# Low parts of the FFN product on GpSimd, and the first maxima of layer 1 turned in two halves

## The edit

In the FFN steps, the low part of the hidden product (`h_lo`, 128x512) is subtracted by GpSimd, where VectorE did it; GpSimd does it last in each step, behind the low parts of the next weights.

In layer 1 the items begin with the 8 short rows of pair 0 (128 to 512 columns), then come its 8 long rows (640 to 1024 columns). The maxima of the short rows are split and turned by themselves behind the first long row, those of the long rows behind the last one. The first three steps of pair 0's score tiles of the first 512 columns stand among the long rows and the rows of pair 1. The base product is gathered in one bank of PSUM, copied out by ScalarE and added by GpSimd, where VectorE added it; all of it stands behind item 14. The long items take two pairs of banks in turn. The first two slots are sorted by ScalarE, where GpSimd did it. The last rotation and its low and high part come while score tiles run. The order of the projections and the places of `sums1`, `output1` and the gates are changed too.

```diff
 
-    seq = []
-    for p in range(PAIRS):
+    seq = [("row", 0, e, t) for t in range(TPC) for e in range(2)]
+    large = [("row", 0, e, t) for t in range(TPC, TT) for e in range(2)]
+    seq += large[:1] + [("turn", 0, 0, None)] + large[1:]
+    for p in range(1, PAIRS):
         rows = [("row", p, e, t) for t in range(TPC) for e, t in ((0, t + TPC), (1, t), (1, t + TPC), (0, t))]
-        ahead = 2
-        seq += rows[:ahead] + ([("turn", p - 1, None, None)] if p else []) + rows[ahead:]
+        ahead = 0 if p == 1 else 3
+        seq += rows[:ahead] + [("turn", p - 1, 1 if p == 1 else None, None)] + rows[ahead:]
     return seq + [("turn", PAIRS - 1, None, None)]
 
 
 ITEMS1 = items1()
...
+ROWS_BEHIND = (3, 4, 5, 6, 7, 8, 9, 10, 11, 13, 14, 16, 17, 19, 20, 21, 23, 24, 26, 27, 29, 30)
+TURNS_BEHIND = {1: 10, 2: 21, 3: 32}
+EARLY_STEPS = 3
+SCORES_BEHIND = {13: 0, 15: 2, 16: 4}
...
+        steps = [(kt, c) for kt in range(TT) for c in range(kt // TPC, NCH)]
+        if p == 0:
+            early = [(kt, 0) for kt in range(EARLY_STEPS)]
+            steps = early + [step for step in steps if step not in early]
+        seq += [(p, kt, c, e) for kt, c in steps for e in range(2)]
...
-NORM1_AT = {69: 0, 73: 1, 91: 2}
-OUT1_AT = {73: 0, 79: 1}
-GATE_STEPS, GATES_FROM = 10, 59
-H_BEHIND = {2: 0, 4: 1}
-BASE_BEHIND = {1: 3, 5: 4, 8: 5, 11: 6, 14: 7}
-V1_BEHIND = {17: 0, 19: 1, 21: 2}
-V1_AT = {3: 3}
-TOP_BEHIND = 12
+INVERT1_AT = {50: 0, 68: 1, 90: 2}
+SUMS1_AT = {62: 0, 69: 1, 91: 2}
+NORM1_AT = {66: 0, 69: 1, 91: 2}
+OUT1_AT = {67: 0, 75: 1}
+GATE_STEPS, GATES_FROM = 10, 68
+H_BEHIND = {1: 0, 5: 1}
+V1_BEHIND = {8: 0, 10: 1, 11: 2, 12: 3}
+BASE_BEHIND = {14: (0,), 15: (1,), 16: (2, 3), 18: (4,), 19: (5,), 20: (6,), 21: (7,)}
+TOP_BEHIND = 18
+LAST_ROPE_AT, LAST_HIGH_AT, LAST_LOW_AT, LAST_STORE_AT, LAST_LOAD_AT = 13, 15, 17, 18, 22
...
                     gu_low(s + 2)
                 if s + 1 < STEPS:
                     dn_low(s + 1)
+                w = width_f(s % FT)
+                pool.wait_ge(h_hi_done, s + 1)
+                if s >= 2:
+                    pool.wait_ge(down_done, TPC * (s - 1))
+                low(h_lo[s % 2][0:w, :], hid[0][0:w, :], h_hi[s % 2][0:w, :], h_done)
...
-                dve.wait_ge(h_hi_done, s + 1)
-                dve.tensor_tensor(h_lo[s % 2][0:w, :], hid[0][0:w, :], h_hi[s % 2][0:w, :].bitcast(F32), ALU.subtract).then_inc(h_done, 1)
...
             pool.wait_ge(own_packed, 2 * KC)
-            for n in range(NG):
-                if n:
-                    pool.wait_ge(q_sorted, n)
-                pool.wait_ge(slot_in1[n], 16 * (2 if n < 2 else 4))
-                r = half1(n)
-                src = q_stage[n // 2 % Q_STAGES][r:r + HALF, :].rearrange("r (h t j) -> r t h j", h=HG, j=SQ)
-                pool.tensor_copy(q_slot1[n // 2][r:r + HALF, :].bitcast(F32R).rearrange("r (t h j) -> r t h j", h=HG, j=SQ), src).then_inc(q_sorted, 1)
+            for n in range(SORTED_BY_ACT, NG):
+                pool.wait_ge(q_sorted, n)
+                pool.wait_ge(slot_in1[n], 16 * 4)
+                sort_q1(pool.tensor_copy, n).then_inc(q_sorted, 1)
 
             pool.wait_ge(q_sorted, NG)
             pool.wait_ge(biaso1_in, 16)
+            pool.wait_ge(own_in, 16 * TT)
             for o in range(OT):
-                pool.wait_ge(own_done, o + 1)
+                pool.wait_ge(base_out, o + 1)
+                pool.tensor_tensor(own[:, o, :], own[:, o, :], res[:, o, :], ALU.add).then_inc(own_biased, 1)
+            for o in range(OT):
+                pool.wait_ge(own_biased, OT + o)
...
+            def base_copy(o):
+
+                act.wait_ge(base_done, o + 1)
+                act.activation(res[:, o, :], bank(7), ACT.Copy).then_inc(base_out, 1)
...
                 act.activation(slot_prob1(p, kt, e)[:, cols], scores_bank1(at)[:, cols.start % CH:CH], ACT.Exp, scale=SCALE).then_inc(p1_ready, 1)
-                if at == S_RING1 - 1:
+                if at == 1:
                     projected1(len(PJ) - 1)
+                if at == 2 * EARLY_STEPS - 1:
+                    base_copy(0)
+                    max_half1(act, 1, 1)
+                    base_copy(1)
+                    act.wait_ge(gap_done, 1)
+                    act.activation(egap, gap, ACT.Exp).then_inc(gap_done, 1)
+                if at == LAST_HIGH_AT:
+                    high1(len(ROPE) - 1)
...
+            def halve_some(c, made):
+
+                top = maxes[0].rearrange("p (e c t) -> p e c t", e=2, c=NCH)[:, :, c, :]
+                some = split_half(c).rearrange("p (e s t) -> p e s t", e=2, s=MROWS)
+                hi, lo = some[:, :, 0, :], some[:, :, 1, :]
                 dve.tensor_scalar(hi, top, -1.0, None, ALU.mult).then_inc(halved, 1)
                 dve.wait_ge(halved, made + 1)
                 dve.scalar_tensor_tensor(lo, top, -1.0, hi.bitcast(F32), ALU.mult, ALU.subtract).then_inc(halved, 1)
...
-            for i in range(len(ROPE)):
+            for i in range(ROPE_EARLY):
                 rope(i)
-                if i > NCH + 1:
-                    lower1(i - 1)
-                if i <= NCH:
+                if i < ROPE_EARLY - 1:
                     lower1(i)
-            lower1(len(ROPE) - 1)
...
-            def add_own(o):
-                dve.wait_ge(base_done, o + 1)
-                if o == 0:
-                    dve.wait_ge(own_in, 16 * TT)
-                dve.tensor_tensor(own[:, o, :], own[:, o, :], bank(o), ALU.add).then_inc(own_done, 1)
+                dve.tensor_tensor(oT1[:, k, :], oT1[:, k, :], sums_bank1(k)[:, 0:OWN], ALU.mult).then_inc(on1_ready, 1)
 
             for j in range(AHEAD1):
                 item1(j)
+                if j == TURN1_AT[(0, 1)]:
+                    lower1(ROPE_EARLY - 1)
                 if j == TOP_BEHIND:
                     top_two()
-                if j == TURN1_AT[0]:
-                    for o in range(OT):
-                        add_own(o)
             for at in range(len(TILES1)):
                 for j in items1_behind(at):
...
             def base(i):
 
                 o, k = divmod(i, KC)
-                if i == KC:
-                    pe.wait_ge(pj_done, PJ.index(("h", 0)) + 1)
-                last = pe.matmul(bank(o), own_tile(k, o), w_base[k], start=k == 0, stop=k == KC - 1)
+                if i == 0:
+                    pe.wait_ge(pj_done, len(PJ))
+                    pe.wait_ge(base_in, 16 * KC)
+                elif k == 0:
+                    pe.wait_ge(base_out, o)
+                last = pe.matmul(bank(7), own_tile(k, o), w_base[k], start=k == 0, stop=k == KC - 1)
                 if k == KC - 1:
...
-                if at >= S_RING1:
+                if at < 2:
+                    pe.wait_ge(pj_done, len(PJ) - 1)
+                elif at < 2 * EARLY_STEPS:
+                    pe.wait_ge(p1_ready, at - 1)
+                elif at >= 2 * EARLY_STEPS + 2:
                     pe.wait_ge(p1_ready, at - S_RING1 + 1)
-                elif at == 2:
-                    pe.wait_ge(own_done, OT)
+                else:
+                    pe.wait_ge(item1_done, SPARE_FREE)
 
             def scores1(at):
 
                 p, kt, c, _ = TILES1[at]
-                if at % PAIR_TILES == 0:
-                    pe.wait_ge(m_in1[p % 2], (p // 2 + 1) * 16 * 2)
+                if at == 0:
+                    pe.wait_ge(m_in1[0], 16 * 2)
+                elif at == 2 * EARLY_STEPS or p and at % PAIR_TILES == 0:
+                    pe.wait_ge(m_in1[p % 2], m_count1(p))
                 if at == 0:
                     pe.wait_ge(tables1, 4)
...
                 item1(j)
                 if j in H_BEHIND:
                     project1(PJ.index(("h", H_BEHIND[j])))
-                if j in BASE_BEHIND:
-                    base(BASE_BEHIND[j])
                 if j in V1_BEHIND:
                     second_v1(V1_BEHIND[j])
-            pe.wait_ge(item1_done, SPARE_FREE)
-            for at in range(len(TILES1)):
+                if j in SCORES_BEHIND:
+                    scores1(SCORES_BEHIND[j])
+                for i in BASE_BEHIND.get(j, ()):
+                    base(i)
+            for at in range(2 * EARLY_STEPS, len(TILES1)):
                 if at % 2 == 0:
                     scores1(at)
-                if at in V1_AT:
```

More of the change, by code:

```diff
@@ L168 @@
 PART_FROM, PART_STEP = 494, 5
-BASE_EARLY = 3
 PJ_EARLY = 1
@@ L219, with rows_of_turn @@
 P_RING1 = 6
[L220 to L225, removed]
-def tiles1():
-    return [(p, kt, c, e) for p in range(PAIRS) for kt in range(TT) for c in range(kt // TPC, NCH) for e in range(2)]
+TURNS1 = [item[1:3] for item in ITEMS1 if item[0] == "turn"]
+TURN1_AT = {item[1:3]: j for j, item in enumerate(ITEMS1) if item[0] == "turn"}
+def rows_of_turn(key):
+    p, c = key
+    return [j for j, item in enumerate(ITEMS1) if item[:2] == ("row", p) and (c is None or item[3] // TPC == c)]
+SPLIT_BEFORE = {max(rows_of_turn(key)) + 1: key for key in TURNS1}
```

(142 more changed lines are left out.)

41 lines of the change are left out of this document (17 added, 24 removed).

## The program it belongs to

```python
xn = layernorm(x)
x = x + mqa(xn, 32 heads of 16, one k/v head, no mask) @ Wo + bo      # layer 0 attention
      + (silu(xn @ Wg.T) * (xn @ Wu.T)) @ Wd.T                        # layer 0 FFN, 1376 wide
xn = layernorm(x)
q, k = rope(xn @ Wq), rope(xn @ Wk)                                   # 32 heads, 8 k/v heads
p = softmax(where(causal, q @ k.T / 4, -inf))                         # layer 1 attention
x = x + (p @ (xn @ Wv)) @ Wo
      + xn @ W_base.T + b_base + lora(top 2 of 8 experts, rank 16)    # layer 1 FFN
```

## The kernel as it stood

| | |
|---|---|
| time, median of 3 runs | 721.98 us (717.88 to 722.17) |
| time of the profiled execution | 719.14 us |
| its span, slowest core (core 1) | 717.3 us |
| spans of the 8 cores | 708.1 to 717.3 us |
| TensorE matmul busy | 686.4 us (96%) |
| VectorE busy | 511.7 us (71%) |
| ScalarE busy | 407.5 us (57%) |
| GpSimd busy | 164.3 us (23%) |
| chain that ended last | PE 86%, DVE 6%, issue 3% |

### Its profile

The page is one execution under the profiler, slowest core; times in us unless marked ns, Lnnn a source line. Parts: engine busy times, 40 slices in busy tenths (PEclk is TensorE's granted clock), DMA queues, the critical chain, the costliest instruction groups (busy, mean ns, idle before and its releaser), DMA issues.

```text
span 717.3 us, 11356 instructions; the slowest of 8 cores (708.1 to 717.3 us)
## 1 busy us (share of the span) xinstructions
PE 686.4 (96%) x4152; PEld 408.3 (57%) x4152; DVE 511.7 (71%) x942; ACT 407.5 (57%) x772; POOL 164.3 (23%) x163
## 2 busy tenths in 40 slices
PE   6999899999999999999999999999999989899997
PEld 5778777877777875434343433434354457465453
DVE  6523577788778887899899999899932087867622
ACT  2563312222312215999999999999965532155533
POOL 4245424234324252400000000630320121220000
PEclk9999999999999999999999999999999999989679
DMA  8556664444553531500000001201000054410000
GB/s 220 147 170 153 140 141 94 97 102 107 127 126 95 148 75 55 194 10 9 10 10 10 9 10 32 50 9 27 25 25 1 1 161 134 121 41 12 9 5 35
DMA packets 53691, 52.86 MB, mean 74 GB/s; under 512 B 10068, under 2 KB 37316, under 8 KB 53636
## 3 DMA queue, kind: packets, MB, share of 16 engines
q1 hardware_dynamic: 53378, 51.77, 28.4%
q10 hardware_dynamic: 258, 0.37, 0.2%
HBM read 41.63 MB, written 7.06 MB: 68 GB/s over the span
## 4 chain that ended last, share of the span: by engine, by line
PE 86%; DVE 6%; issue 3%; ACT 2%; DMA 2%; POOL 0%; SPq 0%; DVEq 0%; ACTq 0%; POOLq 0%
PE ps L1836 17%; PE ps L1756 15%; PE ps L1558 10%; PE ps L1559 9%; PE ps L1560 9%; PE ps L1669 5%; PE ps L1675 4%; PE ps L1898 3%; PE ps L1943 3%; PE ps L1921 2%; DMA buffer<-in_wgu 2%; PE ps L1791 1%; PE ps L1997 1%; PE ps L1821 1%; DVE buffer L1308 1%
## 5 line engine op out<-in xcount | busy, mean ns | idle before, releaser
L1308 DVE TENSOR_REDUCE buffer<-ps 128x1 f32<-128x512 f32 x512 | 331.4, 686 | 57.9 <-PE ps L1669 36.9
L1132 ACT ACTIVATE buffer<-ps 128x512 f32<-128x512 f32 x512 | 265.1, 604 | 29.8 <-PE ps L1756 24.7
L1756 PE MATMUL ps<-buffer 64*128 64x512 f32 x512 | 143.8, 432 | 1.1 <-ACT buffer L1132 1.1
L871 POOL TENSOR_TENSOR buffer<-buffer 128x512 fp32r<-128x512 f32 (+4 forms) x60 | 104.1, 1750 | 161.3 <-ACT buffer L1009 136.9
L1756 PEld LDWEIGHTS ps<-buffer 64*128 64x128 f32 x512 | 71.3, 184 | 117.3 <-ACT buffer L1132 97.0
L1558 PE MATMUL ps<-buffer 128*128 128x512 f32 (+2 forms) x336 | 133.1, 396 | 4.2 <-DVE buffer L1247 2.1
L1836 PE MATMUL ps<-buffer 128*17 128x512 f32 x1024 | 134.8, 598 | 0.9 <-ACT buffer L1118 0.7
L1559 PE MATMUL ps<-buffer 128*128 128x512 f32 (+2 forms) x336 | 131.1, 390 | 0.0
L1560 PE MATMUL ps<-buffer 128*128 128x512 f32 (+2 forms) x336 | 131.0, 390 | 0.0
L1675 PE MATMUL ps<-buffer 64*128 64x512 f32 x332 | 120.7, 433 | 0.0
L1669 PE MATMUL ps<-buffer 128*128 128x512 f32 x180 | 71.6, 398 | 5.1 <-DVE buffer L1308 5.1
(11 more groups left out here) (153 smaller groups left out, 538.5 us busy)
## 6 DMA issues: line engine op xcount, KB each, us to landing
buffer<-in_wgu SPq DMA_DIRECT2D x40, 256.0 KB, 5.1
buffer<-qparts SPq DMA_DIRECT2D x72, 128.0 KB, 5.3
buffer<-in_wdn SPq DMA_DIRECT2D x20, 256.0 KB, 3.0
qparts<-buffer SPq DMA_DIRECT2D x16, 256.0 KB
buffer<-in_x SPq DMA_DIRECT2D x8, 256.0 KB, 5.5
buffer<-buffer SPq DMA_DIRECT2D x59, 32.0 KB, 2.5
buffer<-inverse SPq DMA_DIRECT2D x56, 32.0 KB, 1.8
buffer<-kparts SPq DMA_DIRECT2D x12, 128.0 KB, 3.8
```

The source lines that it names most:

```text
L871: pool.tensor_tensor(raw_lo, raw, hi.bitcast(F32), ALU.subtract).then_inc(done, 1)
L1132: act.activation(prob[at % P_RING], bank(score_bank(at)), ACT.Exp, scale=SCALE).then_inc(p_ready, 1)
L1308: dve.tensor_reduce((other if h[1] else maxes)[b % 2][:, u:u + 1], src, AX_X, ALU.max).then_inc(item_done, 1)
L1756: pe.matmul(bank(score_bank(at)), k_slot[r:r + HALF, kt * P:(kt + 1) * P].bitcast(F32R), q_slot[n][r:r + HALF, c, h % 2, :].bitcast(F32R), ...
```

## Measured

Run time went up by 1.6%.

The changed kernel took 732.46 us (median of 4 executions, 726.17 to 736.90) beside 722.08 us for the kernel before: the ratio is 1.0162 with a 95% interval of 1.0121 to 1.0202, so it is slower by 1.2 to 2.0%. The profiled execution took 731.55 us, its slowest core spanned 729.8 us.

The account below looks back on a forecast made before the run. TensorE was taken to set the end almost everywhere the change acts. About 3 us of idle time, 5 of clock and 1 in the FFN, less about 0.5 for the extra turn, gave 8.5 us: 722 to 713.5 us, range 705 to 721.

Parts of the forecast that it names:

- with a denser stretch the clock should mostly hold: Start of layer 1: filling the gap at 615 to 625 us should mostly stop the clock's fall behind it, 5 us.
- the thin stretch of 615 to 625 us: Start of layer 1: TensorE busy 6.68 of 10 us, waiting for VectorE's maxima of long rows; 3.3 us lost.
- The fall in the old gap: Right behind 615 to 625 us: clock falls to 0.92, 0.50 and 0.55, costing 5.1 us of full-speed work.
- The 3 us of idle time that were to come back: Layer 1: early turning of short rows' maxima lets score tiles and base products fill TensorE's gaps, about 3 us.
- the rows' own waits for the maxima: Layer 1: TensorE's waits for VectorE's maxima, 3.6 us in the whole layer, should mostly go.
- The 1 us forecast for the low part in the FFN: FFN: moving it takes 0.98 us off VectorE in each of 22 steps; only TensorE's waits return, about 1 us.
- The counter-case: FFN: GpSimd's late low part makes TensorE wait 0.7 us in each of 22 steps, 729 us; held unlikely.
- a slower kernel: Whole kernel: chance 0.05, beside 0.53 for faster by over 1% and 0.42 for within 1%.
- The clock falling elsewhere: Whole kernel: a smaller gain because the clock falls in another place, 718 us; called more likely than the 729 us case.

## Review

### Why the prediction was wrong

**Main cause.** In the changed kernel the start of layer 1 keeps TensorE's granted clock at 0.50 for much longer. Over all cores and executions the kernel before lost 13.3 us of a 712.3 us span to the clock (span times one minus the granted clock), the changed kernel 24.1 us of 721.9; on the slowest core, which is the time, it was 16.2 and 34.7 us. What is left when the clock loss is taken off fell by 1.4 us on the mean core. So the work did get a little shorter, and the clock took back far more. With the layer 1 part of the change alone the loss was all there (1.0228 times the time before). In the profiled execution of the kernel before TensorE's clock read 0.50 for 3 to 14 us from 614 to 626 us on, for 10 us near 680 us, and on three cores for 3 to 14 us more near 660 us; in the changed kernel it fell at 630 to 639 us on all eight cores, for 31 us on six, 58 us on the slowest, and 31 and then 38 us on the core with almost the same span.

**The step that failed: "with a denser stretch the clock should mostly hold", worth 5 us.** The forecast took the fall of the clock behind the thin stretch of 615 to 625 us as won once that stretch was filled. The change made one stretch denser (615 to 625 us, 3.3 us idle before, 1.6 us after on the slowest core) and another thin. It spent all its filling work, the rest of v and the base product, by about 630 us, and its early score tiles put off the first values until tile 11. Between 630 and 640 us TensorE of the slowest core was idle for 2.6 of 10 us in three waits of 0.8 to 1.0 us for VectorE's maxima. I had read the old gap and not asked what would stand in the place of the work that was moved there. With three idle-filling matmuls of 1.1 us put in the new gap the fall left that place on all eight cores and came with the next thin stretch, at 642 to 648 us, and the mean clock loss went from 24.1 to 15.9 us in the five fastest executions and 18.9 us over the eight below 745 us; with three base products moved into the gap and nothing added it went to 20.7 us. In the kernel before, four such matmuls in its own gap removed the fall of 615 to 635 us on all cores. So the place of the fall follows the thin stretch. But none of these brought the time back: the two kernels with the new gap filled took 1.0120 and 1.0112 times the time before, with intervals that overlap the 1.0121 to 1.0202 of the change, and over those eight executions the first has a median of 732.3 us. The Trainium skill, "TensorE: Matmul & The Clock Gate", section "A second HAM failure mode: psum-queue depth-cycling", tells of a kernel whose frequent short idles between groups of matmuls, while it cycled through banks of PSUM, made the clock go back and forth. The trace here agrees that short waits can stand ahead of a fall: on core 1 of the changed kernel it was two of 0.82 us. The clock does not go back and forth there but stays at 0.50 for 31 us.

**The clock as a gain was mis-sized too.** The fall in the old gap was priced at 5.1 us. With four matmuls put in that gap of the kernel before the fall was gone, the mean core gained 0.9 us and the kernel nothing (ratio 1.0009, 0.9975 to 1.0043): the clock loss went down by 3.2 us and what is left of the span went up by 2.2 us.

**The 3 us of idle time that were to come back came back in part.** On the slowest cores the transposes that turn the maxima waited 4.1 us before and 0.5 us after. But the rows' own waits for the maxima, forecast mostly to go, went from 3.6 to 4.7 us, and a wait of 1.6 us for a bank was new. The span less the clock loss fell by 1.4 us in all on the mean core.

**The 1 us forecast for the low part in the FFN is too small to be seen.** With the low part moved alone the kernel took 0.999 of the time before (0.9969 to 1.0012), which holds nothing as well as 1 us. The counter-case, GpSimd making TensorE wait 0.7 us a step, did not come: GpSimd still idles 110 of 210 us there, and one such subtraction took 1.29 us there against 0.97 us on VectorE. The 1.8 us that the counter-case took for GpSimd's other subtractions was a mean over shapes: in the kernel before 2.40 us for 128x1024 and 1.42 us for 128x512. The Trainium skill, "GPSIMD Engine Reference", section "Engine selection", calls a product or sum of two inputs about twice as slow on GpSimd; this shape in float32 measured 1.33 times.

**The forecast gave a slower kernel a chance of 0.05.** The trace of the kernel before showed two to four falls of the clock on each core in layer 1, and I counted them only as something to win. "The clock falling elsewhere" was named, but at 718 us, as if a fall could only move and not grow.

**What stays open** is the length. In the changed kernel the fall lasts 31 us on most cores and up to 58 us; the later falls, in the three kernels with the gap filled, lasted 10 to 17 us on 14 cores, 20 to 31 us on three and 44 to 58 us on six, and one core had none. With two matmuls put inside the fall, so that on seven cores TensorE did not wait in it behind its first 1.2 us, it still lasted 31 us on those seven. Nor does a thin stretch bring a fall each time: behind the thinner stretch that the changed kernel still has near 615 us three cores fell and five did not. Two cores running the same order fell at the same time, 641 us, and one rose after 14 us and the other after 55 us. No run here tells what decides between them. Filling the later gaps as well, with a fourth matmul and four score tiles computed three times over, did not bring the time back either (728.07 us).

### What to carry to other kernels

Before work is moved into a gap, write down what stands where it is taken from: here the old gap lost 1.7 us of its idle time, the new one had 2.6 us, and the clock fell behind it for longer. Where the time is that of the slowest of eight cores, split each core's span into span times clock and the remainder, for every execution and not for the profiled core alone; that showed in one line that the work had become shorter and the kernel slower. Give a stage whose clock already falls a real chance to get worse.

### What the runs showed of the hardware

TensorE at 0.50 stayed there for 58 us on the slowest core of the changed kernel while its matmul time was 85 to 100% of every 5 us; half of that is 29 us of clock, behind three waits of under 1 us each. Which core gets the long fall changes between executions: the slowest core of the changed kernel was 2, 5, 3 and 3. In the kernel with the most filling work one core of the chip ended after 707.1 us at a clock of 0.997 and another after 730.3 us at 0.953, in one execution of one program. Matmuls that do nothing useful lowered the mean clock loss by more than they cost the mean core (three of 1.1 us each: 8.2 us less clock loss and 3.9 us more of what is left of the span in the five fastest executions, 5.2 and 3.1 us over the eight below 745 us), but the slowest core, and with it the time, did not follow.
